# First layer of an eight-core kernel: another order of the key and value parts behind the recurrence, two banks for the mixing products

### Which function is being tuned?

```python
# first layer, x is 256 tokens x 256 channels per batch element
xn = ln(x); sx = shift(xn) - xn
xxx = tanh((xn + sx * maa_x) @ maa_w1).reshape(.., 5, 32)      # maa_w1: 256 x 160
x5 = xn + sx * (maa_stack + xxx @ maa_w2)                      # five mixes
w = exp(-exp(time_decay + tanh(x5[1] @ decay_w1) @ decay_w2))
k, v, r = x5[0] @ Wk.T, x5[2] @ Wv.T, x5[3] @ Wr.T;  g = silu(x5[4] @ Wg.T)
def step(s, rkvw):                                             # scan over 256 tokens, 32 heads of 8 x 8
    a = k_t[:, :, :, None] * v_t[:, :, None, :]
    return a + w_t[..., None] * s, einsum('bhk,bhkd->bhd', r_t, u * a + s)
x = x + (groupnorm(att) * g) @ Wo.T
xn2 = ln(x); ...                                               # channel mix with ffn_Wk, ffn_Wr, ffn_Wv
# third layer, used twice
kh = (ctx @ wk + bk);  vh = (ctx @ wv + bv)                    # 256 x 256 @ 256 x 2048 each
```

### What was edited?

It is all in the first layer and at the entry of the second. The mixing product of 160 rows goes into two banks: rows 0 to 127 into `maa`, the last 32 into `maab`, and the second bank's two contraction steps stand behind the first bank and behind the second mix. The first key part moves from in front of the mixes to behind the decay product and behind the spreads. The fifth mix moves behind the second decay product. VectorE adds the third mix in place of GpSimd, GpSimd takes the low parts of the first two values and the seventh read (`POOL_READS = 7`). In y1 the bonus product comes first and not last. Behind the recurrence K3 to K7 and V3 to V5 stand in another order. ScalarE starts the two loads of the first weights after x has landed, and ahead of its first activation. At the entry of the second layer V5 stands whole behind the norm's transposes; its first half stood ahead of them.

```diff
--- before.py
+++ after.py
@@ -152,12 +152,13 @@
     def pinned(owner, **at):
         return [(name, owner, pin) for name, pin in at.items()]
 
-    p = norm("a", (4, 5)) + pinned("s", maa=0) + [(f"mix{f}", "v", n + 1) for n, f in enumerate(MIX_ORDER[:4])]
-    p += pinned("s", K0=5) + [(f"mix{MIX_ORDER[4]}", "v", 0)] + pinned("s", dec1=1, k=2) + pinned("w", dec2=6) + pinned("s", v=3) + pinned("r", r=7)
-    p += pinned("v", vb0=4, vb1=5, vb2=0, vb3=1, vb4=2) + pinned("s", K1=3) + pinned("v", vb5=4)
-    p += pinned("s", g=5) + pinned("v", bonus=0, vb6=1, vb7=2) + pinned("s", K2=3, V0=4) + pinned("v", y0=5, y1=0, var=6)
-    p += pinned("s", V1=7, K3=0) + pinned("v", rs=1) + pinned("s", K4=2) + tokens("wo", (3, 4)) + pinned("s", V2=5, K5=6)
-    p += norm("f", (7, 0)) + pinned("s", V3=1) + pinned("v", kk=2) + pinned("s", rr=3) + tokens("fv", (4, 5)) + pinned("s", K6=6, V4=7, K7=0)
+    p = norm("a", (4, 5)) + pinned("s", maa=0) + [(f"mix{f}", "v", n + 1) for n, f in enumerate(MIX_ORDER[:2])]
+    p += pinned("s", maab=6) + [(f"mix{f}", "v", n + 3) for n, f in enumerate(MIX_ORDER[2:4])] + pinned("s", dec1=1, k=2)
+    p += pinned("w", dec2=6) + [(f"mix{MIX_ORDER[4]}", "v", 0)] + pinned("s", v=3) + pinned("r", r=7)
+    p += pinned("v", vb0=4, vb1=1, vb2=0, vb3=2) + pinned("s", K0=5) + pinned("v", vb4=4) + pinned("s", K1=3) + pinned("v", vb5=1)
+    p += pinned("s", g=5) + pinned("v", bonus=0, vb6=2, vb7=4) + pinned("s", K2=3, V0=1) + pinned("v", y0=5, y1=0, var=6)
+    p += pinned("s", V1=7) + pinned("v", rs=1) + pinned("s", K3=0) + tokens("wo", (3, 4)) + pinned("s", K4=2, V2=5)
+    p += norm("f", (7, 0)) + pinned("s", K5=6, V3=1) + pinned("v", kk=2) + pinned("s", rr=3) + tokens("fv", (4, 5)) + pinned("s", K6=6, V4=7, K7=0)
     p += norm("b", (6, 2)) + fill('b', 3) + tokens("ao", (4, 5), "s") + norm("c", (6, 2)) + tokens("co", (4, 5), "s") + norm("d", (6, 1))
     p += mlp("m1", (2, 3, 0, 7), (4, 5), "s")
     p += norm("g", (6, 1)) + norm("h", (4, 5)) + norm("i", (2, 3))
@@ -335,7 +336,7 @@
         def wide(ap, n, shape):
             return ap.unsqueeze(n).broadcast_to(shape)
 
-        POOL_READS = 6
+        POOL_READS = 7
         turns = BankTurns(bank_plan(), ps, S("bank_full"), {"v": S("bank_free_v"), "s": S("bank_free_s"), "w": S("scan"), "r": S("read_v")},
                           {"dec2": EC * S0, "r": EC * S0 // 2 - POOL_READS})
         LN = {n: k for k, n in enumerate("afbcdghi")}
@@ -739,22 +740,30 @@
                 pe.matmul(ps[:, NB - 1, 0:T], ident[:, :], still[:, :], start=True, stop=True)
 
             pe.wait_ge(S("maa_in"), 48)
-            bank = turns.open(pe, "maa")
-            for k in range(EC):
-                pe.wait_ge(S("t1"), k + 1)
-                pe.matmul(bank[:, 0:T], maa_w1[:, k, 0:P], t1[:, k, :], start=(k == 0), stop=(k == EC - 1), skip_group_check=True)
-                m = pe.matmul(bank[0:RANK, T:2 * T], maa_w1[:, k, P:MIX * RANK], t1[:, k, :], start=False, stop=(k == EC - 1),
-                              skip_group_check=True)
-            turns.close(m)
-            pe_part(pe, "K0", (0,))
-            pe.wait_ge(*turns.emptied("maa"))
-            for n, f in enumerate(MIX_ORDER):
-                if n == 4:
-                    pe_part(pe, "K0", (1,))
+            bank, bank_b = turns.open(pe, "maa"), turns.open(pe, "maab")
+
+            def mixing_b(k):
+                m = pe.matmul(bank_b[0:RANK, 0:T], maa_w1[:, k, P:MIX * RANK], t1[:, k, :], start=(k == 0), stop=(k == EC - 1))
+                if k == EC - 1:
+                    turns.close(m)
+
+            def mix(f):
                 w, r = (maa_w2a, RANK * f) if f < 4 else (maa_w2b, 0)
                 src = xx1a if f < 4 else xx1b
                 pe_channels(pe, turns.open(pe, f"mix{f}"), lambda k, e: w[r:r + RANK, e * P:(e + 1) * P],
                             lambda k: src[r:r + RANK, :], kc=1)
+
+            for k in range(EC):
+                pe.wait_ge(S("t1"), k + 1)
+                m = pe.matmul(bank[:, 0:T], maa_w1[:, k, 0:P], t1[:, k, :], start=(k == 0), stop=(k == EC - 1))
+            turns.close(m)
+            mixing_b(0)
+            pe.wait_ge(*turns.emptied("maa"))
+            mix(MIX_ORDER[0])
+            mix(MIX_ORDER[1])
+            mixing_b(1)
+            mix(MIX_ORDER[2])
+            mix(MIX_ORDER[3])
 
             def mix_ready(f):
                 pe.wait_ge(S("x5"), MIX_ORDER.index(f) + 1)
@@ -771,6 +780,7 @@
             for k in range(EC):
                 m = pe.matmul(bank[0:DEC, 0:T], dec_w1[:, k, :], mixed(1)[:, k, :], start=(k == 0), stop=(k == EC - 1))
             turns.close(m)
+            pe_part(pe, "K0", (0,))
             pe.wait_ge(S("w0_in"), 16)
             project("k", 0, W0.index('Wk'))
 
@@ -793,7 +803,8 @@
                     else:
                         pe.wait_ge(S("read_v"), n - POOL_READS + 1)
                     for j in range(2 * i, 2 * i + 2):
-                        pe.matmul(bank[:, 0:T], centre[:, j, :], st[:, e, j, 0:T], start=(j == 0), stop=False)
+                        m = pe.matmul(bank[:, 0:T], centre[:, j, :], st[:, e, j, 0:T], start=(e == 0 and j == 0), stop=(e == 1 and j == S0 - 1))
+                return m
 
             def read_end(e, bank):
                 pe.wait_ge(*turns.emptied("bonus"))
@@ -801,15 +812,17 @@
 
             pe.wait_ge(*turns.emptied("dec1"))
             pe_channels(pe, turns.open(pe, "dec2"), lambda k, e: dec_w2[:, e * P:(e + 1) * P], lambda k: d1[:, :], kc=1)
+            pe.wait_ge(*turns.emptied("maab"))
+            mix(MIX_ORDER[4])
             project("v", 2, W0.index('Wv'))
             pe.wait_ge(S("w0r_in"), 16)
             project("r", 3, W0.index('Wr'))
             pe.wait_ge(S("spread_set"), 1)
             for n in range(4):
                 spread(n)
-            pe_part(pe, "K1", (0,))
+            pe_part(pe, "K0", (1,))
             spread(4)
-            pe_part(pe, "K1", (1,))
+            pe_part(pe, "K1")
             spread(5)
             project("g", 4, W0.index('Wg'))
             pe.wait_ge(S("centre_in"), 16)
@@ -831,8 +844,9 @@
             pe_part(pe, "V0", (1,))
             read_end(0, bank_y0)
             bank = turns.open(pe, "y1")
-            read_pairs(1, bank, range(4))
-            read_end(1, bank)
+            pe.wait_ge(*turns.emptied("bonus"))
+            pe.matmul(bank[:, 0:T], centre[:, S0, :], bv[:, 1, :], start=True, stop=False)
+            turns.close(read_pairs(1, bank, range(4)))
             pe_part(pe, "V1", (0,))
             pe.wait_ge(S("consts_in"), 16)
             bank = turns.open(pe, "var")
@@ -845,25 +859,23 @@
             pe_part(pe, "K3", (0,))
             pe_part(pe, "V1", (1,))
             pe_part(pe, "V2", (0,))
-            pe_part(pe, "K3", (1,))
             bank = turns.open(pe, "rs")
             pe.wait_ge(S("gn"), 5)
             for e in range(EC):
                 for c in range(TC):
                     m = pe.transpose(bank[:, e * T + c * P:e * T + (c + 1) * P], rstd_wide[:, c, e * P:(e + 1) * P], ident[:, :])
             turns.close(m)
-            pe_part(pe, "K4")
+            pe_part(pe, "K3", (1,))
+            pe_part(pe, "K4", (0,))
             pe.wait_ge(S("w0b_in"), 16)
             pe.wait_ge(S("z"), 1)
             pe_block_out(pe, "wo", lambda k: z[:, k, :], lambda k: w0[:, W0.index('Wo'), k, :], EC)
+            pe_part(pe, "K4", (1,))
             pe_part(pe, "K5", (0,))
             pe_part(pe, "V2", (1,))
+            pe_norm(pe, "f")
             pe_part(pe, "K5", (1,))
-            pe_part(pe, "V3", (0,))
-            pe_norm(pe, "f")
-            pe_part(pe, "V3", (1,))
-            pe_part(pe, "K6", (0,))
-            pe_part(pe, "V4", (0,))
+            pe_part(pe, "V3")
             bank = turns.open(pe, "kk")
             for k in range(EC):
                 pe.wait_ge(S("xk_in"), k + 1)
@@ -875,15 +887,15 @@
             pe_tokens(pe, "rr", lambda k: xr[:, k, :], lambda k: w0[:, W0.index('ffn_Wr'), k, :], EC)
             pe.wait_ge(*turns.emptied("kk"))
             pe_block_out(pe, "fv", lambda k: kk[:, k, :], lambda k: w0[:, W0.index('ffn_Wv'), k, :], EC)
-            pe_part(pe, "K6", (1,))
-            pe_part(pe, "V4", (1,))
-            pe_part(pe, "K7")
+            for name in ("K6", "V4", "K7"):
+                pe_part(pe, name)
 
         def act_layer0(s):
+            s.wait_ge(S("x_in"), 16)
+            s.dma_start(z_a[:, 0:2 * EC * E], d['w0'][:, 0:2 * EC * E]).then_inc(S("w0_in"), 16)
+            s.dma_start(z_a[:, 2 * EC * E:4 * EC * E], d['w0'][:, 2 * EC * E:4 * EC * E]).then_inc(S("w0r_in"), 16)
             s.wait_ge(S("cols_in"), 16)
             s.activation(warm[:, :], cols[:, 0:1], ACT.Tanh)
-            s.dma_start(z_a[:, 0:2 * EC * E], d['w0'][:, 0:2 * EC * E]).then_inc(S("w0_in"), 16)
-            s.dma_start(z_a[:, 2 * EC * E:4 * EC * E], d['w0'][:, 2 * EC * E:4 * EC * E]).then_inc(S("w0r_in"), 16)
             act_norm(s, "a", 'a_ln1_w', 'a_ln1_b')
```

(27 more changed lines are left out.)

### What did one profiled run look like?

One profiled execution on the slowest core, in us unless ns is written; L12 is line 12 of the kernel. 1 busy time (PEld: TensorE's weight loads), 2 busy tenths in 40 slices (PEclk: granted clock), 3 DMA queues, 4 the chain that ended last, 5 costly groups with the idle time before them and its releaser, 6 DMA issues.

```text
span 368.9 us, 6846 instructions; the slowest of 8 cores (368.7 to 369.1 us)
## 1 busy us (share of the span) xinstructions
PE 361.5 (98%) x2450; PEld 306.4 (83%) x2450; DVE 205.4 (56%) x539; ACT 196.1 (53%) x479; POOL 148.8 (40%) x178
## 2 busy tenths in 40 slices
PE   8999999999999999999999999999999999999997
PEld 5588898988868887889789999878999998887776
DVE  4589656479826886302345656534665654128930
ACT  3256234468933898251656655442756652527833
POOL 2235233653322662342347756552658745000010
PEclk9999999999999999999999999999999999999999
DMA  6999835711210500039993000075000000000000
GB/s 169 295 307 242 278 87 125 219 36 56 84 59 0 144 4 0 2 112 290 339 324 132 1 3 0 2 206 166 0 3 1 2 0 2 0 0 2 4 2 14
DMA packets 9381, 34.21 MB, mean 93 GB/s; under 512 B 1058, under 2 KB 2180, under 8 KB 7428
## 3 DMA queue, kind: packets, MB, share of 16 engines
q1 hardware_dynamic: 9060, 32.72, 29.4%
q10 hardware_dynamic: 288, 1.05, 1.2%
HBM read 33.64 MB, written 0.13 MB: 92 GB/s over the span
## 4 chain that ended last, share of the span: by engine, by line
PE 85%; DVE 10%; issue 2%; ACT 1%; DMA 1%; SPq 0%; ACTq 0%
PE ps L1650 8%; PE ps L1630 7%; PE ps L403 7%; PE ps L1661 6%; PE ps L1611 5%; PE ps L651 5%; PE ps L1641 4%; PE ps L628 3%; PE ps L380 3%; DVE z_a L1414 3%; PE ps L1186 2%; DVE z_a L1009 2%; PE ps L2051 2%; PE ps L1238 2%; PE ps L1200 2%
## 5 line engine op out<-in xcount | busy, mean ns | idle before, releaser
L1848 POOL TENSOR_TENSOR z_a<-z_a,z_w 128x512 f32<-128x512 f32 x32 | 33.2, 1039 | 45.4 <-DVE z_w L1782 45.4
L1716 ACT ACTIVATE z_a<-ps,z_w 128x257 f32<-128x257 f32 x64 | 29.8, 471 | 18.7 <-DVE z_w L1774 18.7
L1725 ACT ACTIVATE z_a<-ps 128x512 f32<-128x512 f32 x32 | 19.1, 597 | 30.1 <-PE ps L1641 30.1
L1630 PE MATMUL ps<-kv_zone,z_w 128*128 128x257 f32 x128 | 33.2, 382 | 0.2
L607 POOL TENSOR_TENSOR w_lo<-z_s,w_hi 128x512 fp32r<-128x512 f32 x22 | 28.1, 1279 | 13.0 <-ACT w_hi L602 5.3
L1650 PE MATMUL ps<-z_a,kv_zone 128*128 128x256 f32 x128 | 33.0, 380 | 0.0
L1792 DVE TENSOR_SCALAR w_hi<-ps,cols 128x256 fp32r<-128x256 f32 x32 | 15.5, 484 | 27.4 <-PE ps L1650 27.4
L1774 DVE TENSOR_REDUCE z_w<-ps 128x2 f32<-128x514 f32 x32 | 22.2, 693 | 13.5 <-PE ps L1630 13.5
L1323 ACT ACTIVATE z_a<-z_a 128x256 f32<-128x256 f32 x64 | 27.8, 500 | 0.7 <-DVE z_a L1414 0.5
L1630 PEld LDWEIGHTS ps<-kv_zone,z_w 128*128 128x128 f32 x128 | 22.0, 190 | 2.8 <-DVE z_w L1765 1.0
L1405 DVE SCALAR_TENSOR_TENSOR ps<-ps,z_a 128x512 f32<-128x512 f32 x32 | 21.1, 694 | 5.2 <-PE ps L1186 5.2
(11 more groups left out here) (278 smaller groups left out, 919.8 us busy)
## 6 DMA issues: line engine op xcount, KB each, us to landing
z_s<-wkv_dram SPq DMA_DIRECT2D x32, 256.0 KB, 3.8
z_w<-w_dram SPq DMA_DIRECT2D x2, 1024.0 KB, 7.7
z_s<-wq_dram SPq DMA_DIRECT2D x1, 2048.0 KB, 10.5
z_a<-wo_dram SPq DMA_DIRECT2D x1, 2048.0 KB, 17.9
z_a<-wq_dram SPq DMA_DIRECT2D x1, 2048.0 KB, 14.0
z_w<-wo_dram SPq DMA_DIRECT2D x1, 2048.0 KB, 19.6
z_a<-fc_dram SPq DMA_DIRECT2D x2, 1024.0 KB, 23.6
z_s<-l_w_dram SPq DMA_DIRECT2D x2, 1024.0 KB, 12.1
```

Source lines behind the costliest of these rows:

```text
L1630: m = pe.matmul(ps[:, 2 * (h % 2) + q, 0:KEYS], qT[(h // 2) % 2][:, h % 2, q * P:(q + 1) * P], kT[a][:, h, :], start=True, stop=True)
L1716: m = s.activation(pr[h % 2][:, q, :], ps[:, 2 * (h % 2) + q, 0:KEYS], ACT.Exp, bias=small["neg"][h % 2][:, q:q + 1], accum_out=small["sum ...
L1848: g.tensor_tensor(part, part, wide(small["inv"][h % 2], 2, [P, TC, T]), ALU.mult).then_inc(S("l2_norm"), 1)
```

### How long did it take before?

| | before |
|---|---|
| median of 3 runs | 371.51 us (371.09 to 429.1) |
| profiled execution, its own time | 371.15 us |
| its span, the page's core | 368.9 us |
| PE busy | 361.5 us (98%), 2450 matmuls |
| PE weight load busy | 306.4 us (83%) |
| DVE busy | 205.4 us (56%) |
| ACT busy | 196.1 us (53%) |
| POOL busy | 148.8 us (40%) |
| granted TensorE clock, every core | 1.0 |
| chain that ended last, share by engine | PE 85%, DVE 10%, issue 2%, ACT 1%, DMA 1% |

### What happened to the run time?

Change in run time: +1.8%.

| | before | after |
|---|---|---|
| median | 371.51 us | 377.94 us (377.23 to 378.84, 4 runs) |
| ratio to before | | 1.0178, interval 1.0149 to 1.0207 |
| profiled execution, its own time | 371.15 us | 378.18 us |
| span, by core | 368.7 to 369.1 us | 369.8 to 376.2 us |
| granted TensorE clock, by core | 1.0 on all | 0.986 to 1.0 |

The account below looks back on a forecast made before the run. TensorE, busy 98% of the span, was taken to bound this stretch. Reads closing near 43.0 us against 43.2, a gap of 0.1 to 0.3 and 0.1 us closed were summed to minus 0.2 to 0.4: 371.1 us, range 369.8 to 372.4.

Parts of the forecast that it names:

- The step that failed: Whole change: no matrix product added or dropped, so only idle time and how well products pack could alter.
- Packing at the start: First-layer mixes: two pairs instead of four together, a second 1.06 us charged; spreads start near 22.8 us instead of 23.04.
- Recurrence and reads: From the spreads to the last reads: TensorE limits, the second read bank closes near 43.0 us against 43.2.
- the slack: Spreads to last reads: TensorE has 17.7 us for 17.2 us of work; the moved key half takes the about 0.5 us.
- Fillers behind: Before the second norm: one half less filler (0.86 us) may open 0.1 to 0.3 us; whole value part closes 0.1 us.
- The sum: Whole kernel: the terms together were put at minus 0.2 to 0.4 us, giving 371.1 us.
- The range: Whole kernel: 369.8 to 372.4 us around 371.1 us; the slower ending named was 373.3 us.
- Within 2%: Whole kernel's time against before: chance 0.98 within 2%, 0.01 faster by over 2%, 0.01 slower.

### Why was the prediction wrong?

The forecast was 371.1 us, within 369.8 to 372.4; measured were 377.94 us. The cause is ScalarE's early start of the two 512 KB weight loads, a part of the change that the forecast gave no term: put back to their old place alone, they brought the changed kernel to 371.7 us.

**The step that failed.** "The change neither adds nor drops a matrix product, so it can only alter idle time and how well products pack." The first half is true: 2450 matmuls before and after. But the idle time was counted from the order of instructions alone. The moved loads were not weighed at all, and a third factor, the speed of the products themselves, was missing: they ran at the lower clock, and of the slowest core's 7.2 us that was 4.8. With the loads alone moved in the old kernel it took 376.8 us against 371.3; with them alone put back in the new one it took 371.7 us.

**The chain of the loss.** On the slowest core the loads now start at 3.8 us, beside the small loads that the first products need, and not at 5.7 us. SyncE's queue moved 0.58 MB instead of 0.97 MB from 4 to 8 us, and the context, a 256 KB load that is rounded on ScalarE, landed at 11.75 us on the slowest core; with the loads put back ScalarE had it in use at 7.9 to 8.9 us on all cores. This agrees with the Trainium skill, DMA: Bandwidth & Descriptors, section Issuing engines are not separate DMA queues: loads started by different engines run on the same 16 DMA engines and interleave. Behind the context ScalarE's tanh came late, and TensorE, which needs it for the mixes (the five small products behind the tanh), stood still for 2.3 us. Then its granted clock was 0.50 from 16 to 20 us, the 1.2 GHz level, after a stretch of 4 us in which it was busy for 2.0 us and not 3.7. The Trainium skill, TensorE: Matmul & The Clock Gate, section The HAM clock gate, says that the slow level is the default and that activity lifts it. The trace agrees so far: the clock fell behind the thin stretch and was back at 1.00 by 25 us, with TensorE busy all the time. On the slowest core the mixes began 2.4 us later than with the loads put back (12.73 against 10.29 us), and the spreads, the first products of the recurrence, 7.2 us later (29.93 against 22.71 us); the 4.8 us between are the slower products. With idle products put into the wait the clock stayed at 1.0 on every core and the kernel took 374.28 us, 3.7 us less, though these products take 2.79 us themselves.

**Not one load but whichever comes last.** With the loads early and the context's rounding moved behind the tanh the kernel still took 375.2 us: TensorE then waited up to 1.8 us for the decay weight, landed at 14.98 us. With the loads alone moved in the old kernel it waited 3.3 us for the first key slice. Whether the bytes of the early loads or their second queue cause the delay stays open: with one of the two early the context came hardly sooner.

**Packing at the start.** Forecast: the four mixes as two pairs cost 1.06 us more, and the spreads start near 22.8 us, 0.2 us sooner. The price was right: with the loads put back a pair took 1.07 us where all four had taken 1.10 us. The gain was not: the best core reached the spreads at 22.71 us where the same core had done so at 22.79 us before, and four cores reached them 0.3 to 1.4 us later than before. The first mixes started 1.5 us sooner on that best core, as forecast, and it brought nothing, as TensorE's own queue of work came first.

**Recurrence and reads.** Forecast: TensorE limits, and the bank that sums the second group's reads closes near 43.0 us and not 43.2. With the loads put back the sixteen products of the reads ran from 39.42 to 42.88 us without a gap, and the seven reads on GpSimd took 1.17 us each and were not waited for. From the first spread to that close it took 20.17 us on this core, against 20.18 us before, with one key half (0.87 us) more inside: the mechanism was right, the moved half sat in the slack. But the stretch became no shorter.

**Fillers behind.** Forecast: one key half less ahead of the second norm opens 0.1 to 0.3 us, and the value part that now stands whole at the second layer's entry closes 0.1 us. With the loads put back the way from that close to the second layer's first queries took 0.43 us more on this core: 0.24 us in the channel mix's first product (1.97 us instead of 1.73) and 0.05 us ahead of it, 0.11 us in the transposes of the group statistics, 0.03 us in those of the second norm. That the missing filler causes all four was not tested. The queries' first product then took 1.73 us instead of 1.82, the 0.1 us of the forecast.

**The sum.** The terms of the forecast, 43.0 for 43.2 us, plus 0.1 to 0.3 and minus 0.1, add up to minus 0.2 to nothing, and not to minus 0.2 to 0.4. Measured on that core with the loads put back they are minus 0.1, plus 0.4 and minus 0.1, its span 369.0 us instead of 368.8. So the small gain was not there either; on the kernel's time the ratio of 1.0006, interval 0.9984 to 1.0028, neither bears out nor excludes either sign.

**The range.** 1.3 us each way covered errors in the sum. "Within 2%", given a chance of 0.98, held by the median (1.7%), by luck: its reason, that only idle time and packing could change, was wrong, and the interval of the ratio reaches 2.1%. The range had no room for a clock that falls, and the trace of before showed none: behind the first products the longest wait on TensorE was 0.8 us.

### What carries over to other kernels?

Here two loads that moved earlier left less of the transfers to the loads that were in flight already: 0.58 MB where it had been 0.97. Before moving one, list the small loads in flight beside it, when each lands and which product waits for it; the start of a kernel is where they have no slack. And a wait on a TensorE that is otherwise full can cost more than its length: here a start 2.4 us late brought 4.8 us of slower products on the slowest core, so price both, and ask of each reorder what TensorE has to do if that data comes late.

### What did the runs show of the hardware that was not expected?

- Waits of 1.7 to 2.7 us on TensorE near 10 us were followed by the lower clock on six of eight cores in the changed kernel. It did not go by length alone: core 6 waited 1.7 us and ended at a mean clock of 0.991, core 4 waited 1.9 us and stayed at 1.000. With the loads alone moved in the old kernel one core waited 3.2 us and stayed at 1.000. In all four executions of the changed kernel the slowest core, which sets the time, was one whose clock had fallen (0.986 or 0.991), while at least one other stayed at 0.999 or more; in the profiled one the spans spread from 369.8 to 376.2 us.
- With one 512 KB load early on the second queue, on another chip, the context was in use at 9.3 to 11.8 us, almost as late as with two (9.1 to 12.3 us). Without an early load it was 7.9 to 8.9 us.
- Six products of zeros, 2.79 us, kept the clock at 1.0 on all cores in all four executions and made the changed kernel 3.7 us faster.
- On another chip the kernel before took 376.57 us with mean clocks of 0.977 to 0.992, against 371.32 us at 1.0: compare only runs of one chip. Even on the first chip one of 13 executions of the kernel before had a core at 0.995, which took 372.6 us and not 368.9.
